# An attention and FP4 feed-forward layer on one core: latent products and transposes earlier in TensorE's slot, gate always ahead of up, the softmax reciprocal behind the row maxima

## The chip, the cores and the metric

The kernel runs on one core of a Trainium2 chip. The metric is the device time of one execution in microseconds (us), the lowest number being the best; a kernel's time is the median of its runs. The engines are TensorE (PE in the rows, its weight loads PEld), VectorE (DVE), ScalarE (ACT), GpSimd (POOL) and SyncE (SP), which issues the transfers.

## The reference

For each of 16 sequences of 512 tokens with 256 features, the layer computes a LayerNorm `xn` of `x`, and then

```
kv     = xn @ Wkv_down.T                       # latent, 64 wide
q      = xn @ Wq.T ; k = kv @ Wk_up.T ; v = kv @ Wv_up.T       # 8 heads of 64
attn   = softmax(q k.T / 8) v @ Wo.T
gate   = fp4(xn) @ fp4(w_gate).T ; y = fp4(xn) @ fp4(w_up).T   # 704 wide
ffn    = fp4(silu(gate) * y) @ fp4(w_down).T
out    = x + attn + ffn
```

where `fp4` rounds each block of 16 values to a 4-bit grid with a scale per block.

## The kernel before

The weights are quantized, split into a high and a low part and, for attention, folded together in a lead-in of 14 slots (`LEAD`). Then come 128 slots, one for each sequence and head (`SLOTS`), and a tail of six. Eight slots make one sequence; "slot 0" to "slot 7" below is the place of a slot in its sequence (`t.c % 8`). Each engine has its own program, written out by hand as a function `slot(t)` that is called for every `t`; the order of the calls in it is the order of the engine's work, and semaphores tie the engines together. There is no scheduler.

In a slot TensorE (function `slot`, L1050) computes, in this order: two of the four score blocks whose row maxima are wanted, for the head two slots ahead (`query_scores`, tiles `mx0`, `mx1`, L971); the gate product into the PSUM bank `m1` and the up product into `m0` (`gate`, `up`, six matmuls each, L871); some transposes into `m2` (`turn`, L983, L987); in even slots the weighted values of the two heads before (`weigh`, `po`, L1032) and the softmax denominators (`weights_sum`, into `m2`, L1046); the first two key score blocks (`key_scores`, `st0`, `st1`, L999, L1000), between which odd slots put the query product of a later pair of heads (L1073, also into `m1`); in odd slots the down product into `m0`; the other two score blocks; the other two key score blocks.

What the change moves:

- **The latent product** (`lat_seq`, slot 4, L1099): six matmuls into `m1` that make the next sequence's latent. ScalarE copies it twice (L666, L667), VectorE then forms the low half (L830, tile `lat`, semaphore `lat_lo_done`).
- **The latent transposes** (`ltok_seq`, slot 6, L1106): four transposes into `m1`, which ScalarE copies (L678) and VectorE adds to (L851, tile `lat_tok`, semaphore `ltok_done`).
- **The order of gate and up** in the slot after (5 and 7). `m1` is free for gate only when VectorE has read the latent: `m1_free` waits on `lat_lo_done` or `ltok_done`. `up` writes `m0` and does not wait for that.
- **The reciprocal** (`weighed_pair`, even slots, L794): 128x256 of the denominators in `m2`, which SyncE stores and spreads over the rows (L421, L430) and VectorE multiplies in the next, odd slot (L812, `on`). TensorE writes `m2` again in that slot's `turn`, after `inv_done`.

Before, TensorE does latent product and transposes at the end of their slot:

```
key_scores(t, 1) ... query_scores(t, 2); query_scores(t, 3)
key_scores(t, 2); key_scores(t, 3)
s = lat_seq(t) ...            # L1091 to L1111
```

and VectorE runs, in an even slot: row maxima 0 and 1 (`max_rows`, L723), the activation (`hid`, L764, L768), `ht_lo` (L773), the block scales of the hidden values (L695 to L700, `h_small`), the reciprocal, row maxima 2 and 3, the LayerNorm of a later chunk (L819, `xn`) with its block scales (L695 to L700, `x_small`), and then the latent's part (L830 in slot 4, L851 in slot 6). The LayerNorm chunk is there in every even slot up to the 112th. In the odd slot after, TensorE's query product waits until the activation has read `m1` (`silu_done`, L764).

Of the kernel before, what the change touches and what calls it, by code (L numbers as in the profile page):

```python
# [21 lines left out]
ACT = mybir.ActivationFunctionType  # L22
# [50 lines left out]
def transformer_layer(nc, x, Wq, Wkv_down, Wk_up, Wv_up, Wo, w_gate, w_up, w_down, out):  # L73
    B, T, D = x.shape
    R = Wkv_down.shape[0]
# [7 lines left out]
    CH = T // P  # L83
# [8 lines left out]
    with ExitStack() as ctx:  # L92
# [169 lines left out]
        def next_chunk(t):  # L262

            n = t.plus(11).over(2)
            return n if t.c % 2 and n.within(B * CH) else None
# [10 lines left out]
        def lat_seq(t):  # L276
            s = t.over(H).plus(1)
            return s if t.c % H == 4 and s.within(B) else None

        def ltok_seq(t):  # L280
            s = t.over(H).plus(1)
            return s if t.c % H == 6 and s.within(B) else None

        def weighed_pair(t):

            m = t.plus(-2).over(2)
            return m if t.c % 2 == 0 and m.within(B * PAIRS) else None

        def scaled_pair(t):

            m = t.plus(-3).over(2)
            return m if t.c % 2 and m.within(B * PAIRS) else None
# [5 lines left out]
        def down_chunk(t):  # L298

            n = t.plus(-5).over(2)  # L300
            return n if t.c % 2 and n.within(B * CH) else None
# [278 lines left out]
        def _(act):  # L580
# [18 lines left out]
            def slot(t):  # L599
                def exp(kc):  # L600
                    if t.within(SLOTS):
                        act.wait_ge(st_psum, t.n(CH, kc + 1))

                        if t.over(2).any(CH, kc + 1 - CH):
                            act.wait_ge(pv_done, t.over(2).n(CH, kc + 1 - CH))
                        if kc == 0 and t.any(CH - 1, 1 - CH):
                            act.wait_ge(sum_step, t.n(CH - 1, 1 - CH))
                        act.activation(probs[:, t.c % 2, kc, :], st[kc % 2][:, :], ACT.Exp).then_inc(exp_done, 1)  # L608
# [49 lines left out]
                            act.wait_ge(q_hi_placed[u], m.n(2 * 16))  # L658
                    act.activation(qp_hi[:, :], m1[:, :], ACT.Copy).then_inc(q_hi_done, 1)
                exp(1)  # L660
                exp(2)
                exp(3)
                s = lat_seq(t)
                if s is not None:
                    act.wait_ge(lat_psum, s.n(1, 1))
                    act.activation(lat[:, s.c % 2, :], m1[:, :], ACT.Copy).then_inc(lat_hi_done, 1)  # L666
                    act.activation(lat1[0:R, s.c % 2, :], m1[0:R, :], ACT.Copy).then_inc(lat_hi_done, 1)  # L667
                n = next_chunk(t)
                if n is not None:
                    c, b = n.c % CH, n.over(CH).c % 2  # L670
                    act.wait_ge(xt_psum, n.n(1, 1))
                    act.activation(xt_hi[:, b, :, c * P:(c + 1) * P], m2[:, :].rearrange("p (k q) -> p k q", k=2 * KD),
                                   ACT.Copy).then_inc(xt_hi_done, 1)
                s = ltok_seq(t)
                if s is not None:

                    act.wait_ge(ltok_psum, s.n(1, 1))
                    act.activation(lat_tok[:, s.c % 2, :, 0:R], m1[:, :].rearrange("p (c r) -> p c r", c=CH)[:, :, 0:R],  # L678
                                   ACT.Copy).then_inc(ltok_part, 1)

            for t in LEAD:
                weights(t, 0)
# [6 lines left out]
        def _(dve):  # L689
# [29 lines left out]
            def max_rows(t, qc):  # L719
                u = t.plus(2)  # L720
                if u.within(SLOTS):
                    dve.wait_ge(mx_psum, u.n(CH, qc + 1))
                    dve.tensor_reduce(row_max[:, u.c % 2, qc:qc + 1], mx[qc % 2][:, :], AX.X, ALU.max).then_inc(mx_taken, 1)  # L723
# [19 lines left out]
            def slot(t):  # L743
# [38 lines left out]
                if m is not None:  # L782
# [2 lines left out]
                        for u in range(2):  # L785
                            dve.wait_ge(q_lo_placed[u], m.n(16))
                    dve.tensor_tensor(qp_lo[:, :], m1[:, :], qp_hi[:, :].bitcast(F32), ALU.subtract).then_inc(q_lo_done, 1)
                m = weighed_pair(t)
                if m is not None:

                    dve.wait_ge(den_psum, m.n(1, 1))
                    if m.any(1, -1):
                        dve.wait_ge(inv_stored, m.n(16, -16))
                    dve.reciprocal(inv_den[:, m.c % 2, :], m2[:, 0:T // 2]).then_inc(inv_done, 1)  # L794
                d = down_chunk(t)
                if d is not None:

# [3 lines left out]
                    dve.tensor_tensor(a, m0[:, 0:D], a, ALU.add).then_inc(down_taken, 1)  # L801
                max_rows(t, 2)
                max_rows(t, 3)
                m = scaled_pair(t)
                if m is not None:

# [59 lines left out]
        def _(pe):  # L866
            def limbs(dst, terms):

                ms = [m for lh, ll, rh, rl in terms for m in ((lh, rh), (lh, rl), (ll, rh))]
                for n, (a, b) in enumerate(ms):  # L870
                    last = pe.matmul(dst, a, b, start=(n == 0), stop=(n == len(ms) - 1))  # L871
                return last
# [50 lines left out]
            def m0_free(t):  # L923

                if wov_half(t) is not None:
                    pe.wait_ge(out_done, wov_half(t).n(1, 1))
                elif down_chunk(t) is not None:
                    pe.wait_ge(down_taken, down_chunk(t).n(1, 1))
                elif t.within(SLOTS):
                    pe.wait_ge(hid_done, t.n(1, 1))  # L930
# [78 lines left out]
            def gate(t):  # L1009

                if t.within(SLOTS):
                    m1_free(t.plus(-1))
                    into_hidden(t, m1, 0, gate_psum)

            def up(t):

                if t.within(SLOTS):
                    m0_free(t.plus(-1))
                    into_hidden(t, m0, I, up_psum)
# [30 lines left out]
            def slot(t):  # L1050
                query_scores(t, 0)
                query_scores(t, 1)
                if lat_seq(t.plus(-1)) is None and ltok_seq(t.plus(-1)) is None:
                    gate(t)
                    up(t)
                else:
                    up(t)
                    gate(t)
                turn(t)
                weigh(t)  # L1060
                weights_sum(t)
# [11 lines left out]
                    limbs(m1[:, :], [(wqk_hi[:, k, cols], wqk_lo[:, k, cols], xt_hi[:, b, k, :], xt_lo[:, b, k, :])  # L1073
                                     for k in range(KD)]).then_inc(q_psum, 1)
                key_scores(t, 1)
                d = down_chunk(t)
                if d is not None:

                    if t.within(SLOTS):
                        pe.wait_ge(hid_done, t.n(1, 1))  # L1080
                    else:
                        m0_free(t.plus(-1))
                        m0_free(t.plus(-2))
                    pe.wait_ge(ht_lo_done, d.n(2, 2))
                    limbs(m0[:, 0:D], [(ht_hi[:, u.c % 4, k, :], ht_lo[:, u.c % 4, k, :], wd_hi[:, j, k, :], wd_lo[:, j, k, :])
                                       for j, u in enumerate((d.times(2), d.times(2, 1))) for k in range(NB)]).then_inc(down_psum, 1)
                query_scores(t, 2)
                query_scores(t, 3)
                key_scores(t, 2)
                key_scores(t, 3)  # L1090
                s = lat_seq(t)  # L1091
                if s is not None or ltok_seq(t) is not None:

# [12 lines left out]
                if s is not None:  # L1106

                    pe.wait_ge(lat_lo_done, s.n(1, 1))
                    for c in range(CH):
                        last = pe.transpose(m1[:, c * P:(c + 1) * P], lat[:, s.c % 2, c * P:(c + 1) * P].bitcast(F32), ident[:, :])  # L1110
                    last.then_inc(ltok_psum, 1)  # L1111
                n = next_chunk(t)
                if n is not None:
                    if t.plus(-2).within(SLOTS) or t.plus(1).within(SLOTS):
# [61 lines left out]
```

## Time and profile before

| | |
|---|---|
| runs, us | 1475.17, 1476.88, 1479.99 |
| median, us | 1476.88 |
| profiled execution, first to last instruction (its span, the one time that the profile has), us | 1474.5 |
| PE busy | 1379.2 us, 94% |
| DVE busy | 1175.9 us, 80% |
| POOL busy | 1212.0 us, 82% |
| ACT busy | 713.6 us, 48% |
| chain that ended last | PE 60%, POOL 21%, DVE 10%, issue 5% |

The busy share of an engine counts the time in which it had an instruction under way. Matmuls overlap, so PE's start-to-start distance is what a slot costs, and the time at which a matmul starts against the time at which it could have started is a wait. The chain that ended last follows the work back from the last instruction, at each step to what released it. The slots repeat closely: from the third sequence on, a sequence takes about 85.4 us.

### The profile page before, as it was taken

How to read it: one execution, taken by the hardware profiler on the slowest of the kernel's cores; microseconds unless marked ns; L12 is line 12 of the kernel's file. 1: busy time of each engine (PE TensorE's matmuls, PEld its weight loads, DVE VectorE, ACT ScalarE, POOL GpSimd, SP SyncE). 2: the span in 40 equal slices, each digit the busy share in tenths (PEclk: the TensorE clock that was granted, in tenths of full speed). 3: DMA queues.
4: the chain of work that ended last, by engine and by line, in shares of the span. 5: the costliest groups of instructions: out<-in, count | busy, mean ns of one | idle time of the engine just before them, and what ended most of it. 6: DMA issues, size and time to landing. Idle time of an engine off the chain costs nothing.

```text
span 1474.5 us, 25492 instructions
## 1 busy us (share of the span) xinstructions
PE 1379.2 (94%) x7910; PEld 1022.5 (69%) x7910; DVE 1175.9 (80%) x2472; ACT 713.6 (48%) x1574; POOL 1212.0 (82%) x1336
## 2 busy tenths in 40 slices
PE   1479999999999999999999999999999999999996
PEld 0356677776867777686777677676867777686775
DVE  7677878888888888878888888888788888876662
ACT  3445545545454544545454554545454554545441
POOL 7648888889888888988888898888888888987773
PEclk9689999999999999999999999999999999999998
DMA  4031232122223222222222123222222322222220
GB/s 127 0 79 49 64 87 69 54 74 72 69 61 81 69 65 63 73 78 55 78 73 72 52 73 83 62 66 73 71 54 72 84 65 62 66 69 55 55 58 29
DMA packets 73557, 98.07 MB, mean 67 GB/s; under 512 B 12752, under 2 KB 40144, under 8 KB 73424
## 3 DMA queue, kind: packets, MB, share of 16 engines
q1 hardware_dynamic: 73424, 96.45, 24.8%
q8 instruction: 65, 1.06, 0.3%
q14 instruction: 68, 0.56, 0.1%
HBM read 37.16 MB, written 8.65 MB: 31 GB/s over the span
## 4 chain that ended last, share of the span: by engine, by line
PE 60%; POOL 21%; DVE 10%; issue 5%; ACT 2%; DMA 1%; POOLq 0%; SPq 0%; ACTq 0%; DVEq 0%
PE m L871 29%; PE po L1032 10%; POOL key_sum L518 10%; PE mx L971 5%; PE st L999 5%; PE st L1000 4%; PE m L1046 2%; POOL h_norm L537 2%; POOL h_norm L535 2%; DVE inv_den L794 2%; POOL hq L483 2%; PE m L983 1%; DVE row_max L723 1%; DVE xn L819 1%; POOL h_norm L483 1%
## 5 line engine op out<-in xcount | busy, mean ns | idle before, releaser
L608 ACT ACTIVATE probs<-st 128x512 f32<-128x512 f32 x512 | 284.2, 594 | 321.8 <-PE st L1000 321.8
L518 POOL TENSOR_TENSOR key_sum<-key_sum,probs 128x512 f32<-128x512 f32 x256 | 328.8, 1284 | 36.7
L723 DVE TENSOR_REDUCE row_max<-mx 128x1 f32<-128x512 f32 x512 | 322.7, 671 | 1.2 <-PE mx L971 0.6
L1032 PE MATMUL po<-probs,lat_tok 128*64 128x512 f32 x1024 | 233.8, 599 | 0.0
L999 PE MATMUL st<-q_hi,lat 128*128 128x512 f32 x512 | 217.0, 424 | 0.7 <-ACT probs L608 0.5
L1000 PE MATMUL st<-q_lo,lat 65*128 65x512 f32 x512 | 202.6, 396 | 0.0
L971 PE MATMUL mx<-lat,q_hi 128*128 128x512 f32 x512 | 175.5, 417 | 11.3 <-DMA q_hi<-qp_hi 5.3
L616 ACT ACTIVATE hid<-m 128x352 f32<-128x352 f32 x128 | 59.4, 464 | 245.5 <-PE m L871 245.5
L871 PE MATMUL m<-wgu_hi,xt_hi 128*128 128x352 f32 x512 | 168.4, 329 | 4.1 <-DVE lat L830 0.8
L871 PE MATMUL m<-wgu_hi,xt_lo 128*128 128x352 f32 x512 | 165.8, 324 | 0.0
L871 PE MATMUL m<-wgu_lo,xt_hi 128*128 128x352 f32 x512 | 165.7, 324 | 0.0
L518 POOL TENSOR_TENSOR key_sum<-probs 128x512 f32<-128x512 f32 x128 | 164.3, 1284 | 0.0
L1032 PEld LDWEIGHTS po<-probs,lat_tok 128*64 128x64 f32 x1024 | 67.8, 136 | 123.9 <-issue 123.9
L794 DVE RECIPROCAL inv_den<-m 128x256 f32<-128x256 f32 x64 | 111.9, 1749 | 40.7 <-PE m L1046 40.7
L999 PEld LDWEIGHTS st<-q_hi,lat 128*128 128x128 f32 x512 | 96.5, 188 | 65.1 <-ACT probs L608 26.0
L528 POOL TENSOR_TENSOR on_lo<-on,on_hi 128x512 fp32r<-128x512 f32 x64 | 81.7, 1277 | 59.4 <-ACT on_hi L649 59.4
L537 POOL TENSOR_TENSOR h_norm<-h_norm,h_magic 128x352 f32<-128x352 f32 x128 | 109.8, 858 | 10.0
L535 POOL TENSOR_TENSOR h_norm<-h_norm,h_magic 128x352 f32<-128x352 f32 x128 | 110.8, 866 | 8.8 <-ACT h_magic L635 8.8
L971 PEld LDWEIGHTS mx<-lat,q_hi 128*128 128x128 f32 x512 | 89.6, 189 | 38.1 <-issue 11.0
L871 PE MATMUL m<-wd_hi,ht_hi 128*128 128x256 f32 x384 | 109.0, 284 | 0.8 <-DVE acc L846 0.8
L483 POOL TENSOR_TENSOR hq<-h_norm,h_small 128x352 f32<-128x352 f32 x128 | 100.8, 787 | 10.0
L871 PE MATMUL m<-wd_hi,ht_lo 128*128 128x256 f32 x384 | 109.0, 284 | 0.0
(179 smaller groups left out, 3329.3 us busy)
## 6 DMA issues: line engine op xcount, KB each, us to landing
q_hi<-qp_hi SPq DMA_DIRECT2D x256, 128.0 KB, 2.3
q_lo<-qp_lo SPq DMA_DIRECT2D x128, 128.0 KB, 2.4
inv_b<-inv_rows SPq DMA_DIRECT2D x128, 128.0 KB, 2.9
x_in<-in_L_attn_x_dram SPq DMA_DIRECT2D x64, 128.0 KB, 2.3
acc<-in_L_attn_x_dram SPq DMA_DIRECT2D x64, 128.0 KB, 2.1
out_dram<-acc SPq DMA_DIRECT2D x32, 256.0 KB, 2.6
q_lo<-neg_max SPq DMA_DIRECT2D x128, 2.0 KB
inv_rows<-inv_den SPq DMA_DIRECT2D x64, 4.0 KB
```

What stands on the lines that cost most here:

```text
L483: return pool.tensor_tensor(blocks(dst), blocks(src), per_block.unsqueeze(2).broadcast_to([rows, cols // BLOCK, BLOCK]), ALU.mult)
L518: pool.tensor_tensor(total, first, last, ALU.add).then_inc(sum_step, 1)
L535: pool.tensor_tensor(h_norm[:, :], h_norm[:, :], h_magic[:, :], ALU.add).then_inc(h_round, 1)
L537: pool.tensor_tensor(h_norm[:, :], h_norm[:, :], h_magic[:, :], ALU.subtract).then_inc(h_grid, 1)
L608: act.activation(probs[:, t.c % 2, kc, :], st[kc % 2][:, :], ACT.Exp).then_inc(exp_done, 1)
L723: dve.tensor_reduce(row_max[:, u.c % 2, qc:qc + 1], mx[qc % 2][:, :], AX.X, ALU.max).then_inc(mx_taken, 1)
L794: dve.reciprocal(inv_den[:, m.c % 2, :], m2[:, 0:T // 2]).then_inc(inv_done, 1)
L871: last = pe.matmul(dst, a, b, start=(n == 0), stop=(n == len(ms) - 1))
L971: pe.matmul(mx[qc % 2][:, :], q_hi[:, u.c % QH, qc * P:(qc + 1) * P], lat[:, s.c % 2, :], start=True, stop=True).then_inc(mx_psum, 1)
L999: pe.matmul(st[kc % 2][:, :], lat[:, s.c % 2, keys], q_hi[:, h, :], start=True, stop=False)
L1000: pe.matmul(st[kc % 2][:, :], lat1[:, s.c % 2, keys], q_lo[:, h, :], start=False, stop=True).then_inc(st_psum, 1)
L1032: last = pe.matmul(po[v * R:(v + 1) * R, :], lat_tok[:, s.c % 2, kc, 0:R], probs[:, v, kc, :], start=(kc == 0), stop=(kc == CH - 1))
```

## The change

TensorE's latent product and latent transposes stand right behind the second key score block (ahead of the down product and of score blocks 2 and 3) instead of at the end of the slot. ScalarE's copies of them stand behind its second exponential. Gate goes ahead of up in all slots. VectorE's reciprocal stands behind row maxima 2 and 3; in odd slots there is none. No operation is added or taken away, and no waits other than those that go with the moved operations.

```diff
 # ScalarE, slot
                 exp(1)
-                exp(2)
-                exp(3)
                 s = lat_seq(t)
                 ...
+                s = ltok_seq(t)
+                if s is not None:
+                    act.wait_ge(ltok_psum, s.n(1, 1))
+                    act.activation(lat_tok[...], m1[...], ACT.Copy).then_inc(ltok_part, 1)
+                exp(2)
+                exp(3)
 # VectorE, slot
-                m = weighed_pair(t)
-                if m is not None:
-                    ...
-                    dve.reciprocal(inv_den[:, m.c % 2, :], m2[:, 0:T // 2]).then_inc(inv_done, 1)
                 d = down_chunk(t)
                 ...
                 max_rows(t, 2)
                 max_rows(t, 3)
+                m = weighed_pair(t)
+                if m is not None:
+                    ...
+                    dve.reciprocal(inv_den[:, m.c % 2, :], m2[:, 0:T // 2]).then_inc(inv_done, 1)
 # TensorE, slot
-                if lat_seq(t.plus(-1)) is None and ltok_seq(t.plus(-1)) is None:
-                    gate(t)
-                    up(t)
-                else:
-                    up(t)
-                    gate(t)
+                gate(t)
+                up(t)
                 ...
                 key_scores(t, 1)
+                s = lat_seq(t)
+                ...
+                    limbs(m1[:, :], [(wl_hi[:, k, :], wl_lo[:, k, :], xt_hi[:, b, k, :], xt_lo[:, b, k, :])
+                                     for k in range(KD)]).then_inc(lat_psum, 1)
+                s = ltok_seq(t)
+                ...
                 d = down_chunk(t)
                 ...
                 key_scores(t, 2)
                 key_scores(t, 3)
-                s = lat_seq(t)
-                ...
-                s = ltok_seq(t)
-                ...
```

TensorE from the last part of slot 6 into slot 7, before (`L1110` are the latent transposes; `m0` is up, `m1` gate):

```order
L999 MATMUL st1<-q_hi,lat 128x512
L1000 MATMUL st1<-q_lo,lat1 128x512
L971 MATMUL mx0<-lat,q_hi 128x512
L971 MATMUL mx1<-lat,q_hi 128x512
L999 MATMUL st0<-q_hi,lat 128x512
L1000 MATMUL st0<-q_lo,lat1 128x512
L999 MATMUL st1<-q_hi,lat 128x512
L1000 MATMUL st1<-q_lo,lat1 128x512
L1110 MATMUL m1<-ident,lat 128x128 x4
L971 MATMUL mx0<-lat,q_hi 128x512
L971 MATMUL mx1<-lat,q_hi 128x512
L871 MATMUL m0<-wgu_hi,xt_hi 128x352
```

The same place of the changed kernel (`L1091` are the latent transposes there):

```order
L999 MATMUL st1<-q_hi,lat 128x512
L1000 MATMUL st1<-q_lo,lat1 128x512
L1091 MATMUL m1<-ident,lat 128x128 x4
L971 MATMUL mx0<-lat,q_hi 128x512
L971 MATMUL mx1<-lat,q_hi 128x512
L999 MATMUL st0<-q_hi,lat 128x512
L1000 MATMUL st0<-q_lo,lat1 128x512
L999 MATMUL st1<-q_hi,lat 128x512
L1000 MATMUL st1<-q_lo,lat1 128x512
L971 MATMUL mx0<-lat,q_hi 128x512
L971 MATMUL mx1<-lat,q_hi 128x512
L871 MATMUL m1<-wgu_hi,xt_hi 128x352
```

The transposes have moved ahead of score blocks 2 and 3, and the first product of the next slot is gate, into the bank `m1` that they wrote. Slot 4 moves the six matmuls of the latent product in the same way.

VectorE in the later part of slot 4, before:

```order
L700 RECIPROCAL h_small<-h_small 128x22
L794 RECIPROCAL inv_den<-m2 128x256
L723 TENSOR_REDUCE row_max<-mx0 128x1
L723 TENSOR_REDUCE row_max<-mx1 128x1
L819 TENSOR_SCALAR xn<-x_in,mean_var,rstd 128x256
L695 TENSOR_REDUCE x_small<-xn 128x16
L697 TENSOR_SCALAR x_small<-x_small 128x16
L698 TENSOR_SCALAR x_small<-x_small 128x16
L700 RECIPROCAL x_small<-x_small 128x16
L830 TENSOR_TENSOR lat<-m1,lat 64x512
```

and in the changed kernel:

```order
L700 RECIPROCAL h_small<-h_small 128x22
L723 TENSOR_REDUCE row_max<-mx0 128x1
L723 TENSOR_REDUCE row_max<-mx1 128x1
L803 RECIPROCAL inv_den<-m2 128x256
L819 TENSOR_SCALAR xn<-x_in,mean_var,rstd 128x256
L695 TENSOR_REDUCE x_small<-xn 128x16
L697 TENSOR_SCALAR x_small<-x_small 128x16
L698 TENSOR_SCALAR x_small<-x_small 128x16
L700 RECIPROCAL x_small<-x_small 128x16
L830 TENSOR_TENSOR lat<-m1,lat 64x512
```

Only the reciprocal has changed places, with the pair of row maxima; the subtraction that frees `m1` (L830) still stands behind all of it, as L851 does in slot 6.

## Rows read from the trace of the kernel before

**Rows 1.** One sequence's window: us, busy PE PEld DVE ACT POOL, PE clock, DMA, GB/s.

```profile
767.77:853.20 85.43, 84.20 (x492) 62.49 (x491) 71.89 (x149) 43.03 (x96) 73.50 (x81) 1.00 0.26 69
```

**Rows 2.** Timeline of DVE, slots 4 and 6: start us, us, engine line op, out<-in.

```profile
819.02 1.76 DVE L794 RECIPROCAL inv_den<-m 128x256 f32<-128x256 f32 x1 [0.40 <-PE m L1046]
820.70 1.22 DVE L723 TENSOR_REDUCE row_max<-mx 128x1 f32<-128x512 f32 x2
821.83 0.47 DVE L819 TENSOR_SCALAR xn<-x_in,mean_var,rstd 128x256 f32<-128x256 f32 x1
...
823.00 0.25 DVE L700 RECIPROCAL x_small<-x_small 128x16 f32<-128x16 f32 x1
823.60 0.69 DVE L830 TENSOR_TENSOR lat<-m,lat 64x512 fp32r<-64x512 f32 x1 [0.35 <-ACT lat L666]
...
844.03 0.36 DVE L851 TENSOR_TENSOR lat_tok<-m,lat_tok 128x256 f32<-128x256 f32 x1
```

**Rows 3.** Timeline of PE, end of slot 4 and slot 5.

```profile
819.93 0.64 PE L971 MATMUL mx<-lat,q_hi 128*128 128x512 f32 x2
...
821.37 0.40 PE L871 MATMUL m<-xt_hi,wl_hi 128*128 128x512 f32 x1
...
822.77 0.62 PE L971 MATMUL mx<-lat,q_hi 128*128 128x512 f32 x2
...
824.44 0.40 PE L871 MATMUL m<-wgu_hi,xt_hi 128*128 128x352 f32 x1
...
826.75 0.51 PE L871 MATMUL m<-xt_hi,wqk_hi 128*128 128x512 f32 x1 [0.20 <-DVE hid L764]
```

**Rows 4.** Timeline of PE, end of slot 6 and slot 7.

```profile
840.81 0.64 PE L971 MATMUL mx<-lat,q_hi 128*128 128x512 f32 x2
...
842.25 0.60 PE L1110 MATMUL m<-ident,lat 128*128 128x128 f32 x4
842.60 0.75 PE L971 MATMUL mx<-lat,q_hi 128*128 128x512 f32 x2
...
844.45 0.43 PE L871 MATMUL m<-wgu_hi,xt_hi 128*128 128x352 f32 x1
...
846.79 0.50 PE L871 MATMUL m<-xt_hi,wqk_hi 128*128 128x512 f32 x1 [0.20 <-DVE hid L764]
```

**Rows 5.** Timeline of PE, slot 3: scores, first gate matmul, first query matmul.

```profile
799.80 0.63 PE L971 MATMUL mx<-lat,q_hi 128*128 128x512 f32 x2
800.27 0.33 PE L871 MATMUL m<-wgu_hi,xt_hi 128*128 128x352 f32 x1
...
803.12 0.40 PE L871 MATMUL m<-xt_hi,wqk_hi 128*128 128x512 f32 x1
```

**Rows 6.** Timeline of PE, slots 0 and 1.

```profile
775.39 0.63 PE L971 MATMUL mx<-lat,q_hi 128*128 128x512 f32 x2
...
780.94 0.50 PE L871 MATMUL m<-xt_hi,wqk_hi 128*128 128x512 f32 x1
```

**Rows 7.** Timeline of DVE, slots 0 and 1.

```profile
779.07 0.25 DVE L700 RECIPROCAL x_small<-x_small 128x16 f32<-128x16 f32 x1
...
786.84 0.68 DVE L812 TENSOR_TENSOR on<-po,inv_b 128x512 f32<-128x512 f32 x1
```

**Rows 8.** Timeline of SyncE, slot 1: issue of the two spreading transfers.

```profile
781.33 1.15 SPq L430 DMA_DIRECT2D inv_b<-inv_rows  x2
```

**Rows 9.** Timeline of PE: two gaps, idle time before in brackets.

```profile
92.10 1.19 PE L971 MATMUL mx<-lat,q_hi 128*128 128x512 f32 x2 [2.83 <-issue]
...
1459.63 0.36 PE L871 MATMUL m<-wov_hi,on_hi 128*128 128x256 f32 x1 [3.27 <-POOL on_lo L528]
```

**Rows 10.** Busy time in stretches after these gaps, columns as in rows 1.

```profile
91.70:95.00 3.30, 2.90 (x9) 2.74 (x10) 1.79 (x6) 0.00 (x0) 0.55 (x1) 0.50 0.75 183
95.10:98.50 3.40, 3.40 (x17) 2.42 (x17) 2.74 (x8) 2.19 (x5) 0.60 (x1) 1.00 0.03 8
...
1460.50:1463.80 3.30, 3.30 (x17) 3.30 (x17) 0.00 (x0) 0.00 (x0) 0.00 (x0) 0.50 0.00 0
```

More of the change, by code:

```diff
@@ L667, in slot @@
                     act.activation(lat1[0:R, s.c % 2, :], m1[0:R, :], ACT.Copy).then_inc(lat_hi_done, 1)
+                s = ltok_seq(t)
+                if s is not None:
+                    act.wait_ge(ltok_psum, s.n(1, 1))
+                    act.activation(lat_tok[:, s.c % 2, :, 0:R], m1[:, :].rearrange("p (c r) -> p c r", c=CH)[:, :, 0:R],
+                                   ACT.Copy).then_inc(ltok_part, 1)
+                exp(2)
+                exp(3)
                 n = next_chunk(t)
@@ L673, in slot @@
                                    ACT.Copy).then_inc(xt_hi_done, 1)
-                s = ltok_seq(t)
[L675 to L679, printed above, removed]
             for t in LEAD:
@@ L787, in slot @@
                     dve.tensor_tensor(qp_lo[:, :], m1[:, :], qp_hi[:, :].bitcast(F32), ALU.subtract).then_inc(q_lo_done, 1)
-                m = weighed_pair(t)
-                if m is not None:
-                    dve.wait_ge(den_psum, m.n(1, 1))
-                    if m.any(1, -1):
-                        dve.wait_ge(inv_stored, m.n(16, -16))
-                    dve.reciprocal(inv_den[:, m.c % 2, :], m2[:, 0:T // 2]).then_inc(inv_done, 1)
                 d = down_chunk(t)
@@ L803, in slot @@
                 max_rows(t, 3)
+                m = weighed_pair(t)
+                if m is not None:
+                    dve.wait_ge(den_psum, m.n(1, 1))
+                    if m.any(1, -1):
+                        dve.wait_ge(inv_stored, m.n(16, -16))
+                    dve.reciprocal(inv_den[:, m.c % 2, :], m2[:, 0:T // 2]).then_inc(inv_done, 1)
                 m = scaled_pair(t)
@@ L1075, in slot @@
                 key_scores(t, 1)
[L1076 to L1090, printed above, removed]
                 s = lat_seq(t)
@@ L1111, in slot @@
                     last.then_inc(ltok_psum, 1)
+                d = down_chunk(t)
+                if d is not None:
+                    if t.within(SLOTS):
+                        pe.wait_ge(hid_done, t.n(1, 1))
+                    else:
+                        m0_free(t.plus(-1))
+                        m0_free(t.plus(-2))
+                    pe.wait_ge(ht_lo_done, d.n(2, 2))
+                    limbs(m0[:, 0:D], [(ht_hi[:, u.c % 4, k, :], ht_lo[:, u.c % 4, k, :], wd_hi[:, j, k, :], wd_lo[:, j, k, :])
+                                       for j, u in enumerate((d.times(2), d.times(2, 1))) for k in range(NB)]).then_inc(down_psum, 1)
+                query_scores(t, 2)
+                query_scores(t, 3)
+                key_scores(t, 2)
+                key_scores(t, 3)
                 n = next_chunk(t)
```

## The prediction

> **What bounds the kernel now.** I first took one sequence out of the steady part and asked for the busy time of each engine in it: PE has work under way for 84.20 of 85.43 us [rows 1], at full clock. So TensorE is the bound in the sense that nothing is to be had without taking waits out of its queue, and whatever makes it wait costs time one for one. Then I read the timelines of PE and DVE beside each other for each of the eight slots and looked for matmuls that start later than they could. A slot without waits shows the unhindered distances: in slot 3 the query product starts 3.32 us after the slot's first scores and 2.85 us after gate [rows 5]. In slot 5 the first of these is 3.98 us, in slot 7 it is 4.19 [rows 3, 4]: there TensorE loses 0.66 and 0.87 us, to the latent's hand-over (gate starts only when L830 and L851 have read `m1`) and then to VectorE's activation, which the query product waits for. All else in the change hangs on one chain of VectorE, which is slots 4 and 6 read in order: reciprocal, row maxima, `xn`, `x_small`, then the latent's part [rows 2].
>
> **The reciprocal, in slot 0.** Before, it runs while TensorE does score blocks 0 and 1, as VectorE has nothing else there; it takes 1.76 us, and as the next instruction starts 0.08 before its end, it adds 1.68 [rows 2]. Behind the row maxima it must first wait for score blocks 2 and 3. How long after such a block's start a row maximum can begin no row shows alone; a 512-wide matmul takes 0.40 [rows 3] and a hand-over between DVE and PE took 0.06 (L851 to gate) and 0.15 us (L830 to gate) [rows 2 to 4], so 0.46 to 0.55, and I take 0.5. In slot 0: the block starts at 775.39 [rows 6], the row maxima at 775.89, they take 1.22 [rows 2] to 777.11, the reciprocal adds 1.68 to 778.79. From the start of `xn` to the end of `x_small` is 1.42 us (821.83 to 823.25, rows 2), so `x_small` ends at 778.71 + 1.42 = 780.13, where before it ended at 779.32 [rows 7]. That is 0.8 us later, and what follows on VectorE is row maxima and the activation that the query product of slot 1 (780.94, rows 6) waits for. The row maxima themselves are earlier, and TensorE begins slot 1 sooner, only to stand longer at that product. **+0.8 us**, in the 14 slots 0 that have both a pair of heads and a LayerNorm chunk. In slot 2 I cost the move at nothing: there the output product stands at the end of TensorE's slot and VectorE waits for it anyway; without that cover it would be another 0.8.
>
> The spreading of the reciprocal I also cost at nothing. It is done 2.5 us later than before, and its store is queued in SyncE ahead of the next heads' shift row and the spread. But the spread was issued at 781.33 [rows 8] and `on` began only at 786.84 [rows 7]; a transfer of 2.9 us (table of issues), moved back by the 1 or 2 us by which the store could now be late, still lands first. If not, `on` is late next, and behind it the subtraction that frees `m2`.
>
> **The latent product, slot 4 into 5.** It takes 1.40 us of TensorE (821.37 to 822.77, rows 3). Moved ahead of score blocks 2 and 3 it costs TensorE nothing by itself, but it puts those blocks, and so the row maxima, 1.40 us back: 819.93 + 1.40 = 821.33, row maxima from 821.83 to 823.05, reciprocal to 824.73, `x_small` to 824.65 + 1.42 = 826.07, then L830, 0.69 us with 0.08 overlap, to 826.68. Gate waits for it, and starts 0.15 later, at 826.83. Before, up stood ahead of gate and filled that time; now nothing does, since up is queued behind gate. TensorE's next scores can begin 0.15 after the row maxima (823.20) and last 0.4, so from 823.6 it stands for some 3.2 us. From gate to the query product 2.85 us [rows 5]: 829.68 against 826.75. The activation is not late any more, because gate itself is. **+2.93 us.** That ScalarE copies the latent earlier changes nothing: VectorE doesn't reach the subtraction sooner.
>
> **The latent transposes, slot 6 into 7.** The same with 0.35 us of transposes [rows 4]: score block at 840.81 + 0.35 = 841.16, row maxima 841.66 to 842.88, reciprocal to 844.56, `x_small` to 844.48 + 1.42 = 845.90, L851 (0.36) to 846.18, gate 0.06 later at 846.24, query product at 849.09 against 846.79. **+2.30 us**; TensorE stands from 842.88 + 0.55 = 843.4, 2.8 us.
>
> These two come 15 times each; the last time has no LayerNorm chunk and is 1.42 us shorter in each. Sum: 14 x (0.8 + 2.93 + 2.30) = 84.4, and 1.5 + 0.9 for the last: **+87 us**. Slots 1, 3 and the rest of 5 and 7 follow at their old distances. No old wait is left that could take the delay up, except those already counted.
>
> **The clock.** A PE that stands may get a lower clock. After gaps of 2.83 and 3.27 us [rows 9] the granted clock was 0.50, that is 1.2 instead of 2.4 GHz, for a stretch of some 3.3 us, in the second case even with PE busy throughout; in the first, 9 matmuls went into the stretch, and 17 into the equal one after it at 1.00 [rows 10]. So a fall costs 3.3 x (1 - 9/17) = 1.5 us of a TensorE that is the bound. The new gaps (2.8 and 3.2) are of just this size, 28 of them. Those in the rows stand in thinly filled parts, at the lead-in and the tail, the new ones between dense work, so the bounds are no fall (0) and a fall at each (28 x 1.5 = 42); I take two in three, nearer to the rows, **+28 us**.
>
> The Trainium skill, "TensorE: Matmul & The Clock Gate", section "HAM oscillation — how this bites in real kernels", has it that a wait inside a loop can put the array back to its lower clock in each turn of the loop, so that every turn starts slow. By that the term would be 42 instead of 28. The rows agree that gaps of this size do it; that it happens each time no run here shows yet.
>
> **The sum.** 1474.5 (the profiled execution) + 87 + 28 = 1589.5; the median of the runs lies 2.4 above that execution, so **1592 us**.
>
> **The rivals.**
> - *The clock holds.* The same waits, but none of the gaps lowers the clock: 1476.9 + 87 = 1564. For it: the work around the gaps is dense. Against it: both gaps in the rows.
> - *The clock falls every time*: 1476.9 + 87 + 42 = 1606. For it: the rows. Against it: the rows' surroundings.
> - *The gate isn't held.* Faster: if VectorE came to L830 and L851 by the time TensorE reaches gate, the early latent would have its copies long done, and the 0.66 and 0.87 us of slots 5 and 7 would go: 15 x 1.53 = 23, 1454 us. It decides at 823.6 in slot 4: the chain from score block 2 to L830 (0.5 + 1.22 + 1.68 + 1.42 + 0.6 = 5.4 us) would have to fit into the 2.3 us that TensorE needs from there to gate. Its rows leave no room, and the built order leaves L830 last.
> - *Half is given back*: later slots have slack that I don't see, because VectorE and GpSimd have caught up when TensorE stands. About half of 87 is left, 1520 us. For it: POOL is busy 73.50 of 85.43 us [rows 1], and a lead for it may help a denominator that waits for its sums. Against it: PE's own 84.20.
> - *Nothing happens*, since the waits of before only change their names: within 0.3%, about what a measurement of this kernel can tell from no change (4.4 us).
>
> **How the numbers follow.** Two in three of the gaps at the lower clock 0.60; clock holds 0.17; falls always 0.14; half given back 0.05; nothing 0.02; not held 0.02. So slower 0.96, same 0.02, faster 0.02. The predicted time is the first case's, 1592. The range goes to the two neighbours and takes in what the rows leave open: 0.05 us on the start of the row maxima and a quarter of a microsecond on the rest of each of some 42 places, about 12 us. So 1564 - 12 = 1552 to 1606 + 12 = 1618.
>
> **What would show it.** In the profile after: the reciprocal behind the row maxima, some 2.4 us (slot 0) and 4 us (slot 4) later after the denominators than before; PE idle for about 3 us ahead of gate in slots 5 and 7, ended by L830 and L851, and the query product there without a wait; in slot 1 a longer wait for the activation; a sequence of 91 to 94 us instead of 85.4; falls of the granted clock all along the span. The prediction is wrong if gate in slot 5 starts less than a microsecond after the scores, or if gaps of 3 us are there and the time is still under 1552.

## The result, and the profile of the changed kernel

The changed kernel takes 1614.68 us (median of four runs, 1610.83 to 1619.79) against 1477.39 of the kernel before (four runs, 1475.17 to 1479.99): 1.0934 times as long, with a 95% interval of 1.0909 to 1.0958. That lies inside the predicted range of 1552 to 1618, but 23 us above the predicted 1592. The profiled execution has a span of 1611.2 us, 136.7 more than before, and a mean granted TensorE clock of 0.947 against 0.985.

The page of the changed kernel, busy time (with its share of the span and the count of instructions) and chain that ended last:

```profile
PE 1427.9 (89%) x7910; PEld 1075.5 (67%) x7910; DVE 1158.8 (72%) x2472; ACT 714.0 (44%) x1574; POOL 1212.8 (75%) x1336
PE 64%; POOL 16%; DVE 13%; issue 4%; ACT 1%; DMA 1%; POOLq 0%; SPq 0%; DVEq 0%; ACTq 0%
```

The instructions are the same, yet PE is busy 49 us longer (1379.2 before): its matmuls take longer at a lower clock. The rest of the 137 us is standing. The timeline of PE shows where: the first row is the query product of slot 1, then come the end of slot 4 with slot 5, and the end of slot 6 with slot 7:

```profile
859.33 0.51 PE L871 MATMUL m<-xt_hi,wqk_hi 128*128 128x512 f32 x1 [1.08 <-DVE hid L764]
...
898.31 0.40 PE L871 MATMUL m<-xt_hi,wl_hi 128*128 128x512 f32 x1
...
899.70 0.62 PE L971 MATMUL mx<-lat,q_hi 128*128 128x512 f32 x2
...
901.09 0.88 PE L971 MATMUL mx<-lat,q_hi 128*128 128x512 f32 x2
905.13 0.63 PE L871 MATMUL m<-wgu_hi,xt_hi 128*128 128x352 f32 x1 [3.17 <-DVE lat L830]
...
910.49 0.63 PE L871 MATMUL m<-xt_hi,wqk_hi 128*128 128x512 f32 x1
...
924.72 0.60 PE L1091 MATMUL m<-ident,lat 128*128 128x128 f32 x4
925.08 0.71 PE L971 MATMUL mx<-lat,q_hi 128*128 128x512 f32 x2
...
930.06 0.43 PE L871 MATMUL m<-wgu_hi,xt_hi 128*128 128x352 f32 x1 [2.62 <-DVE lat_tok L851]
```

Against [rows 3] the latent product (898.31) now stands ahead of the score blocks (899.70), and gate stands still for 3.17 us until L830 is done; against [rows 4] the same with the transposes, 2.62 us and L851. In slot 5 the query product starts 5.36 us after gate (905.13 to 910.49) without any wait, where [rows 5] has 2.85 for the same matmuls: that is the clock, not a wait.

The timeline of DVE over the first of these gaps:

```profile
900.12 1.29 DVE L723 TENSOR_REDUCE row_max<-mx 128x1 f32<-128x512 f32 x2 [3.13 <-PE mx L971]
901.33 1.75 DVE L803 RECIPROCAL inv_den<-m 128x256 f32<-128x256 f32 x1
902.99 0.32 DVE L819 TENSOR_SCALAR xn<-x_in,mean_var,rstd 128x256 f32<-128x256 f32 x1
...
904.00 0.25 DVE L700 RECIPROCAL x_small<-x_small 128x16 f32<-128x16 f32 x1
904.29 0.69 DVE L830 TENSOR_TENSOR lat<-m,lat 64x512 fp32r<-64x512 f32 x1
```

Read beside [rows 2]: VectorE itself now stands 3.13 us ahead of the row maxima, since the reciprocal no longer fills that time and the score blocks come 1.4 us later, behind the latent product. Then it works without a pause through row maxima, reciprocal, `xn` and block scales to L830, and from the end of its scores on (901.97) TensorE has nothing. The reciprocal in this chain was done ahead of the score blocks before the change. From the score block to gate it takes 5.43 us (899.70 to 905.13).

The windows of the changed kernel, columns as in [rows 1]: one sequence, then the gap of slot 5, the stretch after it and the one behind that, then the stretch after gate in slot 7 and the one behind that:

```profile
858.12:953.60 95.48, 88.29 (x491) 66.83 (x490) 70.60 (x149) 43.08 (x96) 73.64 (x81) 0.95 0.23 62
900.50:904.20 3.70, 1.46 (x6) 0.64 (x4) 3.63 (x8) 1.43 (x3) 0.03 (x1) 1.00 0.01 2
904.20:911.10 6.90, 5.97 (x20) 5.56 (x21) 3.64 (x8) 1.65 (x5) 4.41 (x4) 0.51 0.01 2
911.10:914.50 3.40, 3.40 (x24) 3.09 (x23) 2.27 (x6) 2.51 (x6) 2.84 (x4) 1.00 0.25 88
931.40:934.80 3.40, 3.40 (x14) 2.96 (x13) 1.55 (x4) 1.53 (x5) 2.88 (x3) 0.52 0.00 0
934.80:938.20 3.40, 3.40 (x24) 3.10 (x23) 2.33 (x6) 2.57 (x6) 2.79 (x4) 0.98 0.25 86
```

The sequence takes 95.48 us instead of 85.43. At the gap in slot 5 the clock is at the lower of its two levels (a mean of 0.51 of 2.4 GHz) for nearly all of 6.9 us; after the one in slot 7 for 3.4 us, in which 14 matmuls go where 24 go in the next 3.4. That is 3.4 x (1 - 14/24) = 1.4 us lost for the short fall.

A slot measured from its first gate or up matmul to that of the next slot shows the whole account (medians over 16 sequences, us; worked out from the starts of these matmuls in both traces):

| slot | 0 | 1 | 2 | 3 | 4 | 5 | 6 | 7 |
|---|---|---|---|---|---|---|---|---|
| before | 10.10 | 9.46 | 12.87 | 11.99 | 10.94 | 9.93 | 10.02 | 10.01 |
| after | 9.84 | 10.48 | 12.87 | 12.02 | 14.47 | 11.79 | 12.98 | 10.81 |
| after, clock held | | | | | | 9.4 | | 9.4 |

The last row is slot 7 in the sequences where the clock held after the gap; slot 5 of the changed kernel has no such sequence, and its 9.4 is that of the experiment "latent_only" below, with the same order of work. So the waits of a sequence are +0.76 (slots 0 and 1), +3.00 (4 and 5) and +2.35 (6 and 7), together 6.11; 14 times that and some 3 us for the last sequence with latents make 89. The other 48 of the 136.7 are the clock. From the lengths of the single slots: in slot 5 it fell 14 times out of 14, ten times for about 6.8 us (slots of 11.6 to 12.1 instead of 9.4, so 2.5 each) and four times for about 3.4 us (10.8 to 11.1, so 1.4 each); in slot 7 it fell 11 times out of 14, for 1.4 each. 25 + 5.6 + 15.4 = 46.

### The profile page after: what moved, and what is told of

Same layout as the page of the kernel before. It is cut to its first block, busy times and chain, and to the rows that moved or that the text cites. A ratio compares the mean times of both kernels' runs of the same rounds, so it can differ in the third digit from the quotient of the medians.

```text
span 1611.2 us, 25492 instructions
## 1 busy us (share of the span) xinstructions
PE 1427.9 (89%) x7910; PEld 1075.5 (67%) x7910; DVE 1158.8 (72%) x2472; ACT 714.0 (44%) x1574; POOL 1212.8 (75%) x1336
## 4 chain that ended last, share of the span: by engine, by line
PE 64%; POOL 16%; DVE 13%; issue 4%; ACT 1%; DMA 1%; POOLq 0%; SPq 0%; DVEq 0%; ACTq 0%
PE m L871 31%; PE po L1032 10%; POOL key_sum L518 8%; PE st L999 6%; PE st L1000 5%; DVE inv_den L803 5%; PE mx L971 5%; PE m L983 2%; PE m L1046 2%; DVE row_max L723 2%; DVE x_small L695 1%; PE m L1120 1%; POOL h_norm L537 1%; POOL h_norm L535 1%; POOL h_norm L483 1%
## 5 line engine op out<-in xcount | busy, mean ns | idle before, releaser
L871 PE MATMUL m<-wgu_hi,xt_hi 128*128 128x352 f32 x512 | 180.3, 352 | 84.4 <-DVE lat L830 46.2
L999 PE MATMUL st<-q_hi,lat 128*128 128x512 f32 x512 | 223.6, 437 | 0.4 <-ACT probs L608 0.2
L1000 PE MATMUL st<-q_lo,lat 65*128 65x512 f32 x512 | 207.4, 405 | 0.0
L971 PE MATMUL mx<-lat,q_hi 128*128 128x512 f32 x512 | 180.0, 419 | 8.0 <-DMA q_hi<-qp_hi 4.0
L871 PE MATMUL m<-wgu_hi,xt_lo 128*128 128x352 f32 x512 | 178.7, 349 | 0.0
L871 PE MATMUL m<-wgu_lo,xt_hi 128*128 128x352 f32 x512 | 177.8, 347 | 0.0
L871 PEld LDWEIGHTS m<-wgu_hi,xt_hi 128*128 128x128 f32 x512 | 104.3, 204 | 95.3 <-issue 50.5
L483 POOL TENSOR_TENSOR x_norm<-xn,x_small 128x256 f32<-128x256 f32 x64 | 39.8, 622 | 158.6 <-DVE x_small L700 158.6
L535 POOL TENSOR_TENSOR h_norm<-h_norm,h_magic 128x352 f32<-128x352 f32 x128 | 110.5, 863 | 52.4 <-ACT h_magic L635 52.4
L999 PEld LDWEIGHTS st<-q_hi,lat 128*128 128x128 f32 x512 | 100.6, 196 | 57.0 <-issue 26.1
L1000 PEld LDWEIGHTS st<-q_lo,lat 65*128 65x128 f32 x512 | 100.9, 197 | 13.7
```

The costliest lines, as they stand in the source:

```text
L535: pool.tensor_tensor(h_norm[:, :], h_norm[:, :], h_magic[:, :], ALU.add).then_inc(h_round, 1)
L971: pe.matmul(mx[qc % 2][:, :], q_hi[:, u.c % QH, qc * P:(qc + 1) * P], lat[:, s.c % 2, :], start=True, stop=True).then_inc(mx_psum, 1)
L999: pe.matmul(st[kc % 2][:, :], lat[:, s.c % 2, keys], q_hi[:, h, :], start=True, stop=False)
L1000: pe.matmul(st[kc % 2][:, :], lat1[:, s.c % 2, keys], q_lo[:, h, :], start=False, stop=True).then_inc(st_psum, 1)
```

## Experiments

Each ratio is against the kernel before, with runs on the same chip. "After" in a diff is the changed kernel.

**1. The gap filled (fill_gap).** Can the clock be told from the waits? In slots 5 and 7 TensorE gets extra matmuls (18 and 15) ahead of gate, whose results in `m0` up overwrites. They do no work for the output, and gate waits for L830 and L851 as in the changed kernel.

```diff
 # TensorE, slot (after)
                 query_scores(t, 1)
+                if t.within(SLOTS) and (lat_seq(t.plus(-1)) is not None or ltok_seq(t.plus(-1)) is not None):
+                    ...
+                    for n in range(18 if lat_seq(t.plus(-1)) is not None else 15):
+                        pe.matmul(m0[:, 0:HALF], xt_hi[...], wgu_hi[...], start=True, stop=True)
                 gate(t)
```

> The changed kernel with 18 (slot 5) and 15 (slot 7) extra matmuls of 352 columns into the bank m0 ahead of gate, whose results up overwrites: TensorE is busy (2.9 and 2.4 us at 0.16 each) while it would wait. Theory (the 22 us that the prediction lacked are falls of the clock, 50 us in all where the prediction had 28): the lower clock vanishes from slots 5 and 7, nothing else moves, a slot 5 takes 9.3 us instead of 10.8 to 12.1 and the time is about 1477 + 87 = 1564. Rival (the clock's part is the predicted 28, the rest is some other wait): about 1587, with the slots 5 still over 10 us.

Measured: 1569.39 us, 1.0624 (1.0607 to 1.0641). A window of 88 us in it (one sequence takes 91.6 us there), and its gate and query product in slot 5 from the timeline of PE:

```profile
840.00:928.00 88.00, 85.93 (x501) 64.88 (x500) 66.96 (x145) 42.10 (x94) 70.50 (x77) 1.00 0.23 62
```

```profile
880.43 0.40 PE L871 MATMUL m<-wgu_hi,xt_hi 128*128 128x352 f32 x1 [0.32 <-DVE lat L830]
...
883.34 0.40 PE L871 MATMUL m<-xt_hi,wqk_hi 128*128 128x512 f32 x1
```

The clock is at 1.00 throughout, here and in all the trace from 98.7 to 1546.0 us, and the query product comes 2.91 us after gate instead of 5.36. More matmuls make the kernel 45 us faster. So the clock alone costs about 45 us, and the waits alone (1567.4 - 1474.5 in spans, less some 2 us by which the extra matmuls of slot 7 run over) about 91.

**2. The reciprocal alone (recip_only).** The kernel before with nothing but the reciprocal moved.

```diff
 # VectorE, slot (before)
-                dve.reciprocal(inv_den[...], m2[...])      # behind h_small
                 max_rows(t, 2)
                 max_rows(t, 3)
+                dve.reciprocal(inv_den[...], m2[...])
```

> The kernel before with the reciprocal behind row maxima 2 and 3, nothing else. Theory (one chain on VectorE, each part worked out from the rows of before): slot 1 0.8 us later, the latent's subtraction 1.0 us later in slot 5 and 1.45 in slot 7, behind a reciprocal that waits for the score blocks: 14 x 3.25 = 46, about 1523, TensorE's gaps at 1.1 to 1.6 us and the clock unhurt. Rival (the move is covered by work elsewhere, only the latent's move costs): within 0.5% of before.

Measured: 1519.56 us, 1.0294 (1.0277 to 1.0311). The timeline of PE, slots 5, 7 and 1, first matmul that waits in each:

```profile
760.91 0.40 PE L871 MATMUL m<-wgu_hi,xt_hi 128*128 128x352 f32 x1 [1.03 <-DVE lat L830]
...
782.25 0.43 PE L871 MATMUL m<-wgu_hi,xt_hi 128*128 128x352 f32 x1 [1.44 <-DVE lat_tok L851]
...
804.80 0.50 PE L871 MATMUL m<-xt_hi,wqk_hi 128*128 128x512 f32 x1 [1.08 <-DVE hid L764]
```

By slot lengths +0.67, +0.94 and +1.36 us in slots 0/1, 4/5 and 6/7, 14 times 2.97 = 42. No gap of 1.03 or 1.44 us lowered the clock. The wait of slot 1 in the changed kernel (1.08) is this one: it comes from the reciprocal alone.

**3. The latents alone (latent_only).** The changed kernel with the reciprocal back in its old place: latents early, gate ahead of up.

```diff
 # VectorE, slot (after)
+                dve.reciprocal(inv_den[...], m2[...])      # behind h_small, as before
                 max_rows(t, 2)
                 max_rows(t, 3)
-                dve.reciprocal(inv_den[...], m2[...])
```

> The changed kernel with the reciprocal back in its old place: latent products and transposes early, gate first. Theory: in slot 4 the score blocks come 1.40 us later, VectorE waits for them and reaches L830 at 825.0 in the old time, gate stands 1.5 us, the query product is 1.25 us later; in slot 7 0.66 us: 14 x 1.9 = 27, about 1504, no falls of the clock. Rival (the latent's move alone makes the gaps of 3 us): 1560 or more, with falls.

Measured: 1516.45 us (1510.01 to 1523.62), 1.0270 (1.0226 to 1.0315): some 12 us above what I expected, because I had taken it that gaps of 1.6 us leave the clock alone. Two gates of slot 5 in its timeline of PE, and the windows behind them:

```profile
314.59 0.40 PE L871 MATMUL m<-wgu_hi,xt_hi 128*128 128x352 f32 x1 [1.59 <-DVE lat L830]
...
403.10 0.40 PE L871 MATMUL m<-wgu_hi,xt_hi 128*128 128x352 f32 x1 [1.59 <-DVE lat L830]
```

```profile
314.60:318.00 3.40, 3.40 (x16) 3.25 (x17) 2.10 (x4) 0.47 (x1) 3.11 (x3) 0.66 0.00 0
318.00:321.40 3.40, 3.40 (x17) 2.86 (x15) 2.26 (x6) 2.90 (x8) 1.81 (x3) 0.84 0.13 40
403.10:406.50 3.40, 3.40 (x21) 3.16 (x22) 2.30 (x5) 1.22 (x4) 3.11 (x3) 1.00 0.00 0
```

The gap is the same to 0.01 us, the order of the work around it is the same, and the clock falls in one case and not in the other. It fell in 7 of 14 sequences, each time for 3.4 us, which lengthens the slot by some 1.4 us (one of the seven slots is 3.1 longer, but 1.4 of that is a wait of the scores for the transfer of `q_hi`), and never after the 1.05 us of slot 7. So the length of a gap doesn't settle a fall here, and the time of this kernel scatters over its runs.

**4. Up ahead of gate (after_up_first).** The changed kernel with the old order of gate and up in slots 5 and 7.

```diff
 # TensorE, slot (after)
-                gate(t)
-                up(t)
+                if lat_seq(t.plus(-1)) is None and ltok_seq(t.plus(-1)) is None:
+                    gate(t)
+                    up(t)
+                else:
+                    up(t)
+                    gate(t)
```

> The changed kernel with up ahead of gate again in slots 5 and 7. Theory: gate starts when it did (it hangs on VectorE, not on up), up now fills 0.96 us of the gap, which shrinks to 2.2 and 1.7 us; the query product comes 0.5 us sooner each time, 15 us in all, and the falls get fewer or cease: between 1614 - 15 = 1599 (all falls stay) and 1549 (none stays). Rival (the order of gate and up is what makes the wait): back near 1480.

Measured: 1555.03 us, 1.0527 (1.0510 to 1.0545), 60 us less than the changed kernel. Its waits, in all:

```profile
PE m L871 <- DVE lat L830: 33.4, 16, 2.2
...
PE m L871 <- DVE lat_tok L851: 24.8, 16, 1.7
```

In the changed kernel these are 47.8 and 38.2 us. Up takes 0.96 us out of each gap, and the clock falls 7 and 2 times out of 14 instead of 14 and 11, about 1.1 us each. Between the profiled executions there are 56 us (1611.2 - 1555.0): some 36 are the clock, and by the slot lengths some 18 are waits.

**5. Gate ahead of up alone (gate_first_only).** The kernel before with only the order of gate and up changed in slots 5 and 7 (the edit of 4 the other way round).

> The kernel before with gate ahead of up in all slots, nothing else. Theory: gate starts when it did, since the latent's subtraction is where it was, and up, which stood ahead of it, comes behind: the query product starts 0.54 us later in slot 5 and 0.51 in slot 7, 15 x 1.05 = 16, about 1493, no falls of the clock (gaps under 1.3 us). Rival (order doesn't matter, the activation is as early as before): within 0.5% of before.

Measured: 1491.21 us, 1.0101 (1.0086 to 1.0116). In slots 4 to 7 it loses 0.70 + 0.77 us a sequence, 20.6 in 14, but slots 1 and 2 are 0.13 and 0.38 shorter (9.33 and 12.49), 7 in 14; the difference of 13.6 is near the 14.8 measured. TensorE's denominators in slot 2 no longer wait for GpSimd's sums (1.4 us of such waits in all, 5.2 before): GpSimd gets ahead while TensorE stands. That is the "half is given back" of my rivals, and here it is a third.

**6. The latent's part ahead of the reciprocal (latent_ahead).** A way to keep the early latents: L830 and L851 straight behind the row maxima, then the reciprocal.

```diff
 # VectorE, slot (after)
                 max_rows(t, 2)
                 max_rows(t, 3)
+                dve.tensor_tensor(low, m1[R:P, :], ...)      # L830, slot 4
+                dve.tensor_tensor(whole, m1[...], whole, ...)  # L851, slot 6
                 dve.reciprocal(inv_den[...], m2[...])
                 ...
-                dve.tensor_tensor(low, ...)
                 ...
-                dve.tensor_tensor(whole, ...)
```

> The changed kernel with VectorE's part of the latent (L830, L851) straight behind row maxima 2 and 3, ahead of the reciprocal, the LayerNorm and its scales. Theory (gate is held only because these two stand last in VectorE's chain): gate starts within 0.3 us of the scores in slots 5 and 7, no falls; what is left is the activation behind the late reciprocal: 0.8 us in slot 1, 1.6 in slot 5, 1.1 in slot 7, so 14 x 3.4 = 48, about 1525. Rival (something else holds gate, ScalarE's copies say): near 1565 to 1615.

Measured: 1538.74 us, 1.0421 (1.0406 to 1.0437). Its timeline of PE, end of slot 4 and slot 5:

```profile
860.38 0.40 PE L871 MATMUL m<-wgu_hi,xt_hi 128*128 128x352 f32 x1 [0.32 <-DVE lat L801]
865.04 0.51 PE L871 MATMUL m<-xt_hi,wqk_hi 128*128 128x512 f32 x1 [1.59 <-DVE hid L764]
```

Gate is let go (0.32 instead of 3.17), but what stood ahead of L830 before now stands behind it, and the activation with it: the query product waits 1.59 us. The wait has changed its place. The clock doesn't fall there (slot 5 takes 11.1 us in every full sequence), after a wait of the same 1.59 us as in experiment 3, and the kernel is 76 us faster than the changed one. It is also 14 us slower than expected: the waits of the denominators for GpSimd's sums, which the estimate of 1525 left out, are 17.8 us in all, where the kernel before has 5.2.

**7. The same with the reciprocal in its old place (latent_ahead_old_recip).** Nothing late is left that I knew of, so this should have beaten the kernel before.

> Latent products and transposes early and gate first as in the changed kernel, but the reciprocal in its old place and L830, L851 straight behind row maxima 2 and 3. Theory: gate starts at once, the query product comes at the old time in slot 5 and 0.5 us sooner in slot 7: 1470, at most 1477 if GpSimd, whose x_norm in slot 4 starts 1.7 us later, makes the denominators of slot 6 late. Rival (early latents cost by pushing the score blocks back, wherever their low half stands): 1490 or more.

Measured: 1497.02 us, 1.0136 (1.0119 to 1.0153). The theory fell. Its waits:

```profile
POOL x_norm L483 <- DVE x_small L700: 106.8, 61, 3.6
...
PE m L871 <- DVE hid L764: 14.8, 26, 0.7
PE m L1046 <- POOL key_sum L518: 11.8, 33, 0.8
...
PE m L871 <- DVE lat L808: 6.2, 16, 1.5
```

Before, these were 78.4, 6.1, 5.2 (11 waits) and 2.4 us (L808 is L830 here). L830 and L851 now stand ahead of `x_small`, GpSimd gets it later (`x_norm`), and TensorE's denominators wait for the key sums: 6.6 us more. That is a third of the 20 us lost. The query product waits 8.7 us more for the activation, and gate 3.8 more for L808. My reading was that GpSimd, busy 82% of the kernel before, slips as a whole and is the next engine to be late; these rows alone don't show that the two other waits come from it.

**8. The activation ahead of the row maxima (cand_b).** On top of 7, in odd slots, against the wait of the query product for it.

```diff
 # VectorE, slot (7)
-                max_rows(t, 0); max_rows(t, 1)     # odd slots
                 dve.scalar_tensor_tensor(h, ...)   # L764
+                max_rows(t, 0); max_rows(t, 1)     # odd slots
```

> The same as the run before this one, and the activation ahead of row maxima 0 and 1 in odd slots on VectorE. Theory: the wait of the query product (0.4 us in slots 1, 5 and 7) goes, but in slot 2 the denominators wait for GpSimd's sums instead, which nothing here makes earlier: 1 to 10 us under the run before this one, 1465 to 1470. Rival (row maxima that come later make the scores wait): slower than the run before this one.

Measured: 1498.89 us, 1.0150 (1.0135 to 1.0165). The waits of the query product for L764 (14.8 us in 7) are gone, those of the denominators for the key sums grew from 11.8 to 29.6 us. Nothing is gained, where 1 to 10 us were expected: another exchange of one wait for another.

**9. LayerNorm ahead as well (norm_ahead_slot4).** On top of 7, a test of the reading that GpSimd is late: in slot 4 `xn` and its scales ahead of row maxima 2 and 3, and on GpSimd `rstd` (L555, 128x1) ahead of the rounding of `h_norm` (L535), so that `xn` finds it ready.

```diff
 # VectorE, slot 4 (7)
+                dve.tensor_scalar(xn[...], ...); scales(xn[...], x_small[...], ...)
                 max_rows(t, 2); max_rows(t, 3)
                 dve.tensor_tensor(low, ...)
-                dve.tensor_scalar(xn[...], ...); scales(xn[...], x_small[...], ...)
 # GpSimd, slot
+                pool.tensor_tensor(rstd[...], rstd[...], minus_half[...], ALU.pow)
                 (rounding of h_norm, x_norm)
-                pool.tensor_tensor(rstd[...], rstd[...], minus_half[...], ALU.pow)
```

> The run with early latents, L830 and L851 behind the row maxima and the old place of the reciprocal, and two moves more: in slot 4 VectorE does the LayerNorm chunk and its scales ahead of row maxima 2 and 3, in the time in which it waits for their score blocks, and GpSimd does its power for that chunk (L555) ahead of the rounding of the hidden values. Theory (that run was slow because GpSimd's x_norm began later in slot 4, so that its sums and with them the denominators came late in the slots after): the wait of the denominators for the sums goes in slot 6, about 1472 to 1482. Rival (early latents cost in TensorE's own order): unchanged near 1497.

Measured: 1483.81 us, 1.0055 (1.0041 to 1.0068): 13 us better than 7, just above the expected 1472 to 1482 and still slower than before. Its waits:

```profile
POOL x_norm L483 <- DVE x_small L701: 50.9, 60, 3.9
...
PE m L1060 <- POOL key_sum L518: 7.3, 20, 0.8
```

GpSimd waits half as long and the denominators wait less, as the reading has it. Which of the two moves did it isn't told apart here. What is left sits in slots 4 and 5, together 0.83 us a sequence longer than before (12.30 + 9.40 against 20.87), where TensorE now waits for the row maxima (0.41 us ahead of `mx`) and L830 (0.32).

**10. GpSimd's part alone (rstd_early).** The kernel before with only `rstd` moved as in 9.

> The kernel before with GpSimd's power for the LayerNorm chunk (L555) ahead of its rounding of the hidden values, nothing else. Theory: the LayerNorm of slots 0 and 2 waits 0.1 to 0.6 us less for it and its duration of 0.87 us falls to about 0.46 where it no longer meets GpSimd's product, so the query product of slot 1 is up to 0.4 us sooner: 1470 to 1477. Rival: GpSimd's chain is the same length in all and sets the denominators of slot 2 anyway: within 0.3% of before.

Measured: 1470.46 us (1468.65 to 1471.89), 0.9961 (0.9949 to 0.9974): 0.4% faster than the kernel before. The timeline of PE, denominators of slot 2:

```profile
791.08 0.64 PE L1047 MATMUL m<-key_sum,ones 128*32 128x256 f32 x8
```

The same matmuls of the kernel before, at 793.87, stood for 0.44 us for the key sums. In all, these waits fall from 5.2 to 1.4 us, slots 1 and 2 are 0.12 and 0.37 us shorter (9.34 and 12.50), slots 6 and 7 together 0.2 longer: 14 x 0.3 = 4, near the 5 measured. In slot 0 `xn` takes 0.40 us instead of 0.87 and the query product of slot 1 comes 0.23 us sooner after gate (2.85 against 3.08), as the theory has it; in slot 2 `xn` still takes 0.86. The rival's denominators do not hold it up, since their waits are gone.

## Why the prediction was off, step by step

- **The chain of VectorE** (row maxima, reciprocal, `xn`, scales, latent's part) was read right. Row maxima began 0.42 (900.12 against 899.70) and 0.51 us (925.59 against 925.08) after their block, 0.5 predicted. From score block to gate 5.43 and 4.98 us, predicted 5.50 and 5.08; gaps of 3.17 and 2.62, predicted 3.2 and 2.8. The reciprocal starts 2.62 us (slot 0) and 4.00 us (slot 4) after the denominators end, where before it was 0.11 and 0.07; predicted 2.4 and 4 later.
- **The waits**, predicted +0.8, +2.93 and +2.30 a sequence, were +0.76, +3.00 and +2.35; 87 in all against 89 by slots and 91 by experiment 1. The +0.8 of slot 0 is in part luck: it took `xn` and its scales with the 1.42 us of slot 4, where slot 0 itself had 1.82 (777.50 to 779.32), which would have made 1.2. After the change they take 1.26 us there, as `xn` takes 0.31 instead of 0.87, and I had given no reason for that.
- **The edits costed at nothing** cost nothing: slot 2 is as long as before, slot 3 to 0.03, and `on` waits nowhere for the spread of the reciprocal (its waits in the trace: none).
- **The clock** is the step that failed. "I take two in three, nearer to the rows, +28" against 46 to 48 measured. Two sizes were wrong in it. It fell in 25 of the 28 gaps, not in 18.7: the neighbourhood of dense work, for which I had taken a third off, gave next to no protection. And ten of the falls lasted twice as long as those in [rows 10], so the mean price was 46/25 = 1.84 us, not 1.5. 28 + 6.3 x 1.5 + 25 x 0.34 = 46. My bound of 42 for "a fall at each" was no upper bound, because it took its price from falls of one length. The trace of the kernel before holds a longer one, which the prediction passed over: at a third gap of the same size (3.19 us) the clock was at its lower level from 1450.2 to 1457.0, so for 6.8 us.

```profile
1451.64 0.88 PE L983 MATMUL m<-ident,hq 128*128 128x128 f32 x3 [3.19 <-POOL hq L483]
```

```profile
1450.20:1453.50 3.30, 1.86 (x9) 1.89 (x10) 0.49 (x2) 0.49 (x1) 1.22 (x2) 0.50 0.07 18
1453.60:1456.90 3.30, 2.76 (x13) 2.46 (x12) 0.47 (x3) 0.00 (x0) 0.00 (x0) 0.50 0.18 61
```

That the time still lies inside the range is in part luck. The 12 us between 1606 and 1618 were allowed for distances on VectorE, which came out right; what took 9 of them was mostly the longer falls. For the same reason a sequence takes 94.8 us (median of 15), above the 91 to 94 named as a sign.

The Trainium skill, "TensorE: Matmul & The Clock Gate", section "HAM oscillation — how this bites in real kernels", as weighed in the prediction, has the array going back to its lower clock in each turn of a loop whose wait is long enough. In slot 5 the trace agrees (14 of 14), in slot 7 nearly (11 of 14), and experiment 3, with half the turns, shows that the outcome of a turn can be either way.

- **The rivals.** "The clock falls every time" (1606) came nearest, and still 9 us short, for the price of a long fall. "The clock holds" gave 1564; experiment 1, which makes it hold, gave 1569. "Half is given back" is a true mechanism in experiment 5. In the changed kernel nothing of it shows: the denominators' waits for the sums are 7.2 us against 5.2 before, and GpSimd's own wait for `x_small` doubles (158.6 against 78.4 us).
- **The parts do not add up, and the clock is why in the main.** The reciprocal alone costs 42 us, latents with gate first 39, 81 together, and the changed kernel 137. Of the 56 missing, some 36 are the clock: 46 us against the 10 of experiment 3. The gaps of the parts, 1.03 to 1.59 us, lowered it in 7 of 56 cases; those of both together, 2.6 and 3.2, in 25 of 28. Another 18 or so are waits, 6.1 us a sequence against 3.0 and 1.9 in the parts (the 2 us left over are less than the runs of experiment 3 differ): the 0.5 that slots 1 and 2 gain in experiments 3 and 5 is lost, and in slots 4 and 5 it is 3.00 against 0.94 + 1.42. There up, which filled part of the reciprocal's delay in experiment 2, stands behind gate; that this is the whole of the 0.64 was only argued.

What stays open: what decides whether a gap of 1.6 us is followed by a fall (7 of 14 in experiment 3, none in 6). In experiment 3 the gaps that were followed by a fall and those that were not were the same to 0.01 us. The two lengths of fall differ in where they begin. In slot 5 of the changed kernel the ten long ones began 0.6 to 1.7 us ahead of gate, while TensorE stood; the four short ones there and the eleven in slot 7 began 0.75 to 1.55 us behind it. The long fall of the kernel before began 1.5 us ahead of its matmul, the one at 91.7 us [rows 10] only 0.4 ahead, and was short. Why one begins sooner than another isn't shown.

## What to carry to other kernels

Moving a product earlier gains nothing if the instruction that frees its bank stays where it was in its engine's queue; ask of each moved operation which instruction on which queue ends the wait, and add up what now stands ahead of it. Where TensorE is the bound, put the matmul that waits for nothing ahead of the one that waits (up ahead of gate), as it fills the gap twice over, once as work and once for the clock. Price a new gap by its wait and by a range of falls, and take the length of a fall from every gap of that size in the old trace, the longest included; and look for a small instruction in a full queue (0.55 us of `rstd` on GpSimd) before moving large ones.

## What I had not expected of the hardware

- The granted clock fell after gaps of 1.59 us in the midst of dense work (7 of 14 times) and of 1.67 (2 of 14) or 2.2 us (7 of 14, experiment 4), and didn't after 1.03 to 1.44 us (0 of 28, experiment 2), nor after 1.59 us at another place (0 of 14, experiment 6). These are counts of this kernel and no limit follows from them.
- Falls came in two lengths, about 3.4 us (1.1 to 1.4 us lost) and about 6.8 us (2.5 lost). In the row 904.20 to 911.10 above, the lower clock began 0.9 us ahead of gate, within the gap, and outlasted a dense gate and up.
- 495 extra matmuls made a kernel 45 us faster, as they kept the clock up through waits that they couldn't shorten.
